# Five-layer attention kernel: projection pieces cut in halves and placed at other points between the first layer and the second cross layer

## The chip, the cores and the metric

The kernel runs on all 8 cores of one Trainium2 chip. Each core computes one batch element and exchanges nothing with the others. The metric is the device time of the slowest core, in microseconds (us); lower is better. The engines of a core are TensorE (PE, with its weight loads as PEld), VectorE (DVE), ScalarE (ACT), GpSimd (POOL) and SyncE (SP, which here only issues DMAs). Each engine works through its own list of instructions in the order written; semaphores hold it back where it needs another engine's result.

## The reference, cut to what matters

Everything is fp32, with 128 positions per core (the input x is 128 x 256, the context too). Four layers follow each other; this change concerns the first three attention stages:

```
# layer 0: attention of 16 heads over z1ss with u1ss added in, over the feature axis
x = attn_out + z1ss
x = (x - mean(x)) * rsqrt(var(x) + 1e-5)
# layer 1: grouped-query attention, 32 query heads of 8, 8 key/value heads, context = ctx
q = x @ Wq + bq ; k = ctx @ Wk + bk ; v = ctx @ Wv + bv
x = layernorm(softmax(q k^T / sqrt(8) + mask) v @ Wo + bo + x)
# layer 2: two cross attentions of 16 heads of 128, each over ctx and one learnt key/value, then an MLP
x = x + cross_attention(layernorm(x), ctx, wq1, wk1, wv1, wo1, ...)
x = x + cross_attention(layernorm(x), ctx, wq2, wk2, wv2, wo2, ...)
# layer 3: self attention, cross attention, MLP
```

The keys `ctx @ wk` and values `ctx @ wv` of both cross attentions in layer 2 depend only on the context, so they can be computed at any time before they are used.

## The kernel before, in words

Nothing is scheduled by a planner: the order of every engine's work is written out by hand in `build_program`, one function per engine (`e` is the engine). A helper such as `l1.pe_transposes(e, 3)` emits one engine's part of a step; its partners on the other engines are called in their own lists.

The keys and values of the two cross layers are cut into 16 **pieces** (`CrossKeysValues`, `kv`). An even piece makes keys of four heads: 8 matmuls 128x128 on TensorE (line 956 before), then 4 activations on ScalarE that add the bias (L967). An odd piece makes 512 columns of values: 2 matmuls 128x512 (L952), then one addition on VectorE (L979), which also needs a row of biases that GpSimd prepares (`pool_rows`, L1000). The trace counts each fp32 matmul twice, so a key piece shows as x16 and a value piece as x4. Each piece has a weight chunk of 512 KB in a ring of 15 slots; the piece's end frees the slot for a later chunk, in the order of the table `RELEASED`.

Each matmul result goes to one of eight PSUM banks (`scores0`, `scores1`, `probsT0`, `probsT1`, `context`, `output`, `project`, `filler`). `g.claim(e, bank, evacuated)` makes TensorE wait until the bank's last result has been read. Before the change pieces 7 to 11 all use `filler`; the others alternate between `filler` and `project`.

The pieces stand between the steps of other layers. Pieces 0 to 3 are in the last steps of layer 0 (`L0_PIECES`), 4 to 6 between its closing sum and the queries of layer 1 (`L1_BEFORE`), 7 to 11 inside layer 1, 12 and 13 ahead of the transposes of the first cross layer's norm, 14 and 15 ahead of those of the second (`L2_BEFORE`).

The path of layer 0's end: `output(7)` (L376) adds the last product, VectorE adds x (`dve_sum`, L520), TensorE transposes the sum (`pe_sum`, L410), VectorE normalises it (L536), TensorE makes the queries (`pe_queries`, L691) and transposes back (`pe_back`, L419).

Layer 1 works in 8 blocks r of four heads, four blocks per half m. Per block: scores (L704, four at once), mask and maximum on VectorE (`dve_max`, L843), for odd blocks a subtraction on GpSimd (`pool_shift`, L911), the exponential on ScalarE (`act_exp`, L794 and L797), four transposes (`pe_transposes`, L719), a copy on ScalarE for even and on VectorE for odd blocks (L809, L854). After four blocks, `pe_attend` (L734), a copy, `pe_back` (L748), `dve_normalise` (L870 and L872), `pe_context` (L755); at the end `pe_output` (L762 and L765) and the norm on VectorE.

`keep_warm` (L199) runs matmuls whose result nobody uses: 3 and 2 in layer 1's tail (`WARM_L1_TAIL`), and 4 ahead of the second cross layer's norm (`WARM[1]`).

The cross layers begin with the norm's transposes (L604), the normalised hT on ScalarE and VectorE (L609, L615), and two steps of queries (L1046) into `filler` and `project`, then the residual (L627) and the first scores (L1058).

## Time and profile before

| | us |
|---|---|
| median of 3 runs | 233.2 |
| lowest and highest | 230.74, 234.82 |
| the profiled execution | 231.8 |
| its span, slowest core (core 1) | 228.9 |
| spans of the 8 cores | 223.9 to 228.9 |

The span runs from a core's first to its last instruction; the profiled execution's own time lies 2.9 us above the slowest core's span. Times inside the profile count from the start of core 1's span. Core 1's mean granted clock was 0.970, where three cores had 1.000.

### The profile page before, as it was taken

The page shows a single profiled execution, that of the slowest core. Times are in us where ns is not written, and L with a number is a line of the kernel's source. Part 1 is how long each engine was busy: PE and PEld are TensorE (multiplying, and loading weights), DVE is VectorE, ACT ScalarE, POOL GpSimd, SP SyncE. Part 2 cuts the span into 40 slices and gives each one's busy share as a digit, 9 for nine tenths or more (in the row PEclk, how much of TensorE's full clock was granted, in tenths as well). Part 3 has the DMA queues.
Part 4 walks back from the last instruction along what each step waited for, and adds up shares of the span by engine and source line. Part 5 has one row for each costly group of instructions (what it writes and reads, how often), then busy time and mean ns, then how long its engine had stood idle before and what let it go on. Part 6 is the DMA issues. An engine that isn't in the chain of part 4 may idle for free.

```text
span 228.9 us, 3963 instructions; the slowest of 8 cores (223.9 to 228.9 us)
## 1 busy us (share of the span) xinstructions
PE 207.2 (91%) x1402; PEld 167.5 (73%) x1402; DVE 106.7 (47%) x355; ACT 103.6 (45%) x340; POOL 43.0 (19%) x66
## 2 busy tenths in 40 slices
PE   7999999999989789697999899999986999799985
PEld 6877767786748365475998788997775858579784
DVE  0068777757534565436233432334422276458310
ACT  2155555556312475512875215854362237128450
POOL 1011113254108177001222100322000000000000
PEclk9999999999999999999999999999999589967999
DMA  6999999999988997323500016999300000000000
GB/s 154 289 296 347 340 214 280 332 331 334 346 298 281 284 316 243 95 87 104 177 0 0 3 47 227 291 328 325 161 3 0 0 4 0 0 0 3 0 0 23
DMA packets 9954, 37.54 MB, mean 164 GB/s; under 512 B 1104, under 2 KB 1616, under 8 KB 9296
## 3 DMA queue, kind: packets, MB, share of 16 engines
q1 hardware_dynamic: 9648, 35.20, 48.8%
q0 software_dynamic: 288, 2.10, 2.6%
q8 instruction: 11, 0.18, 0.3%
q14 instruction: 7, 0.06, 0.1%
HBM read 37.16 MB, written 0.13 MB: 163 GB/s over the span
## 4 chain that ended last, share of the span: by engine, by line
PE 71%; DVE 11%; ACT 8%; issue 6%; DMA 2%; POOL 2%; DVEq 0%; POOLq 0%
PE output L1090 6%; PE project L315 6%; PE filler L956 5%; PE filler L1046 3%; PE filler L325 3%; PE project L1046 3%; PE output L1229 3%; PE scores L1058 3%; PE filler L952 2%; ACT work L443 2%; PE scores L338 2%; PE context L1077 2%; DMA rows_and_weight_ring<-in_first 2%; PE context L366 2%; PE project L952 2%
## 5 line engine op out<-in xcount | busy, mean ns | idle before, releaser
L443 ACT ACTIVATE work<-scores,stats 128x256 f32<-128x256 f32 x32 | 14.9, 477 | 15.2 <-DVE stats L486 15.2
L578 POOL TENSOR_TENSOR stats<-stats,minus_half 128x1 f32<-128x1 f32 x7 | 3.8, 541 | 74.1 <-DVE stats L574 74.1
L956 PEld LDWEIGHTS filler<-ctxT,rows_and_weight_ring 128*128 128x128 f32 x128 | 15.3, 192 | 3.0 <-issue 2.7
L1090 PE MATMUL output<-rows_and_weight_ring,l_contextT 128*128 128x256 f32 x64 | 16.7, 388 | 0.8 <-DVE l_contextT L1171 0.6
L315 PEld LDWEIGHTS project<-rows_and_weight_ring 128*128 128x128 f32 x112 | 15.0, 211 | 3.1 <-issue 1.9
L956 PE MATMUL filler<-ctxT,rows_and_weight_ring 128*128 128x128 f32 x128 | 15.7, 276 | 1.3 <-DVE l_values L979 0.9
L1186 POOL TENSOR_TENSOR work<-work,stats 128x256 f32<-128x256 f32 x16 | 9.8, 611 | 37.9 <-DVE stats L1165 37.9
L315 PE MATMUL project<-rows_and_weight_ring 128*128 128x128 f32 x112 | 15.5, 297 | 0.8 <-DMA rows_and_weight_ring<-in_first 0.8
L1143 ACT ACTIVATE work<-scores,stats 128x129 f32<-128x129 f32 x32 | 11.5, 365 | 10.4 <-DVE stats L1161 10.3
L514 POOL TENSOR_TENSOR work<-work,stats 128x512 f32<-128x512 f32 x8 | 8.3, 1039 | 39.5 <-DVE stats L501 39.5
L1407 ACT ACTIVATE masked_scores<-masked_scores,stats 128x128 f32<-128x128 f32 x32 | 10.2, 392 | 11.7 <-DVE stats L1458 11.7
L1090 PEld LDWEIGHTS output<-rows_and_weight_ring,l_contextT 128*128 128x128 f32 x64 | 11.0, 190 | 2.8 <-issue 1.3
L1171 DVE TENSOR_TENSOR l_contextT<-context,rows_and_weight_ring 128x256 f32<-128x256 f32 x14 | 5.9, 424 | 11.0 <-PE context L1077 10.8
L486 DVE TENSOR_REDUCE stats<-scores 128x2 f32<-128x512 f32 x16 | 10.2, 681 | 0.6 <-PE scores L338 0.6
L1161 DVE TENSOR_REDUCE stats<-scores 128x2 f32<-128x258 f32 x16 | 6.8, 423 | 6.3 <-PE scores L1058 6.0
L1046 PE MATMUL filler<-hT,rows_and_weight_ring 128*128 128x128 f32 x64 | 8.6, 277 | 1.2 <-issue 1.2
L967 ACT ACTIVATE l_keysT<-filler,rows_and_weight_ring 128x128 f32<-128x128 f32 x16 | 4.6, 369 | 11.0 <-PE filler L956 10.9
L952 PE MATMUL project<-rows_and_weight_ring,ctxT 128*128 128x512 f32 x20 | 9.4, 593 | 0.0
L967 ACT ACTIVATE work<-filler,rows_and_weight_ring 128x128 f32<-128x128 f32 x16 | 4.6, 368 | 10.4 <-PE filler L956 10.4
L1165 DVE RECIPROCAL stats<-stats 128x2 f32<-128x2 f32 x16 | 2.7, 166 | 14.0 <-ACT work L1143 14.0
L514 DVE TENSOR_TENSOR work<-work,stats 128x512 f32<-128x512 f32 x8 | 8.8, 1097 | 0.3
L1046 PEld LDWEIGHTS filler<-hT,rows_and_weight_ring 128*128 128x128 f32 x64 | 7.8, 191 | 1.6 <-issue 1.6
(228 smaller groups left out, 490.3 us busy)
## 6 DMA issues: line engine op xcount, KB each, us to landing
rows_and_weight_ring<-in_l_v SPq DMA_DIRECT2D x12, 512.0 KB, 16.9
rows_and_weight_ring<-in_l_qk SPq DMA_DIRECT2D x8, 512.0 KB, 13.7
rows_and_weight_ring<-in_l_k SPq DMA_DIRECT2D x8, 512.0 KB, 18.7
rows_and_weight_ring<-in_l_q SPq DMA_DIRECT2D x8, 512.0 KB, 5.5
rows_and_weight_ring<-in_l_o SPq DMA_DIRECT2D x8, 512.0 KB, 7.3
rows_and_weight_ring<-in_l_m SPq DMA_DIRECT2D x8, 512.0 KB, 11.7
l_value_rows<-in_l_rows SPq DMA_DIRECT2D x2, 1024.0 KB, 26.8
work<-in_l_rows POOLq DMA_DIRECT2D x2, 1024.0 KB, 9.7
```

Source lines behind the costliest of these rows:

```text
L315: mm = e.matmul(bank[:, q * D + s * P:q * D + s * P + P], w[:, q, 2 * s + m, :], src[:, s * P:s * P + P], start=m == 0, stop=m == 1)
L443: a = e.activation(self.E[:, n % 3, h, i, :], self.S(h)[:, i, :], ACT.Exp, bias=self.nm[:, n % 3, h, i:i + 1], accum_out=self.sums[:, n % ...
L486: e.tensor_reduce(self.nm[:, n % 3, h, :], self.S(h), AX.X, ALU.max, negate=True)\
L514: e.tensor_tensor(probs, probs, self.rc[:, n % 3, h, :].unsqueeze(2).broadcast_to([P, 2, D]), ALU.mult)\
L952: mm = e.matmul(bank[:, :], g.cT[:, c, :], w[:, c, :], start=c == 0, stop=c == KC - 1)
L956: mm = e.matmul(bank[:, h * P:h * P + P], w[:, c, h * P:h * P + P], g.cT[:, c, :], start=c == 0, stop=c == KC - 1)
L967: a = e.activation(g.l2_k[layer][:, 4 * i + h, 0:P], g.bank[self.bank(n)][:, h * P:h * P + P], ACT.Identity, bias=g.col(f"l2_k{layer}")[:, ...
L1046: mm = e.matmul(bank[:, h * P:h * P + P], w[:, c, (2 * at + h) * P:(2 * at + h + 1) * P], g.hT[:, c, :], start=c == 0, stop=c == KC - 1)
L1090: mm = e.matmul(g.bank["output"][:, 0:D], self.pair(g.l2_cx[:, n % 2, :])[:, h, :], w[:, 2 * at + h, :], start=False, stop=n == NPAIR - 1 ...
L1143: a = e.activation(g.l2_E[:, n % 3, h, :], g.bank[f"scores{n % 2}"][:, h * (P + 1):(h + 1) * (P + 1)], ACT.Exp, bias=self.nm[:, n % 3, h:h ...
L1186: e.tensor_tensor(probs, probs, self.rc[:, n % 3, :].unsqueeze(2).broadcast_to([P, 2, P]), ALU.mult)\
L1407: e.activation(s, s, ACT.Exp, bias=self.nm[:, k, h:h + 1], scale=-1.0).then_inc(self.exp.sem, 1)
```

## The change: what it does

A piece may now be emitted in two halves (`halves`): half 0 waits for the weights and claims the bank, half 1 signals its end. A half is 4 matmuls 128x128 or one matmul 128x512. The same 16 pieces are emitted in the same order, and no matmul of the computation is added or dropped. Their places move; pieces 7, 9 and 11 go to the banks `output`, `scores0` and `context`; the queries of layer 1 are signalled one half at a time and use two banks; the five warming matmuls of layer 1's tail and the four ahead of the second cross layer's norm go. The first half of `pe_back` in layer 1 moves from `filler` to `project` and behind the transposes of block 6. On the other engines the evacuations of the pieces move with them, and GpSimd does its subtractions of blocks 1, 3 and 5 ahead of the bias rows 4.

The core of the diff:

```diff
@@ RELEASED
-            "l2_v03", "l2_k10", "l2_v10", "l2_k11", "l2_v11", "l2_k12", "l2_v12", "l1_b"]
+            "l2_v03", "l2_k10", "l2_v10", "l2_k11", "l1_b", "l2_v11", "l2_k12", "l2_v12"]
@@ Layer1.pe_queries
-        bank = g.claim(e, "context", (self.q, 1))
         for m in range(2):
+            bank = g.claim(e, ("context", "scores0")[m], (self.q, m + 1))
...
+            mm.then_inc(self.q_full, 1)
@@ Layer1.pe_scores
+        e.wait_ge(self.q, m + 1)
         if m == 0:
-            e.wait_ge(self.q, 1)
@@ CrossKeysValues
-        if 7 <= n < 12:
-            return "filler"
-        return ("filler", "project")[n % 2]
+        return {7: "output", 8: "filler", 9: "scores0", 10: "filler", 11: "context"}.get(
+            n, ("filler", "project")[n % 2])
...
+        bank = g.bank[self.bank(n)]
+        for half in halves:
+            if kind:
+                mm = e.matmul(bank[:, :], g.cT[:, half, :], w[:, half, :], start=half == 0, stop=half == 1)
+            else:
+                for h in (2 * half, 2 * half + 1):
...
@@ tables
-L0_PIECES = {6: [0], 7: [1], 8: [2], 9: [3]}
-L1_BEFORE = [4, 5, 6]
-L2_BEFORE = [[12, 13], [14, 15]]
-WARM = [0, 4, 0, 1, 7, 9]
-WARM_L1_TAIL = [3, 2]
+L0_PIECES = {6: [0], 7: [1], 8: [2]}
+WARM = [0, 0, 0, 1, 7, 9]
@@ ScalarE
             l1.act_probs(e, 0)
+            kv.act(e, 6)
             l1.act_exp(e, 2)
-            kv.act(e, 8)
...
@@ VectorE
                 norms[i].dve_normalise(e)
-                for p in L2_BEFORE[i]:
-                    kv.dve(e, p)
                 norms[i].dve_scale(e)
+                if i == 0:
+                    kv.dve(e, 11)
                 norms[i].dve_bias(e)
+                kv.dve(e, 13 + 2 * i)
@@ GpSimd
+            kv.pool_rows(e, 2)
+            kv.pool_rows(e, 3)
+            l1.pool_shift(e, 1)
+            l1.pool_shift(e, 3)
+            l1.pool_shift(e, 5)
+            kv.pool_rows(e, 4)
+            l1.pool_shift(e, 7)
+            for n in range(5, 8):
                 kv.pool_rows(e, n)
```

TensorE from layer 0's last output product to the queries of layer 1, first before and then after. L376 is the product, L410 the transposes of the sum, L956/L957 and L952/L953 the key and value pieces, L691 the queries:

```order
L952 MATMUL project<-rows_and_weight_ring,ctxT 128x512 x2
L366 MATMUL context<-work 64x256 x4
L376 MATMUL output<-work,rows_and_weight_ring 128x256
L410 MATMUL probsT<-rows_and_weight_ring 128x128 x2
L956 MATMUL filler<-ctxT,rows_and_weight_ring 128x128 x8
L952 MATMUL project<-rows_and_weight_ring,ctxT 128x512 x2
L956 MATMUL filler<-ctxT,rows_and_weight_ring 128x128 x8
L691 MATMUL context<-hT,rows_and_weight_ring 128x128 x4
```

After:

```order
L366 MATMUL context<-work 64x256 x4
L953 MATMUL project<-rows_and_weight_ring,ctxT 128x512
L376 MATMUL output<-work,rows_and_weight_ring 128x256
L957 MATMUL filler<-ctxT,rows_and_weight_ring 128x128 x4
L410 MATMUL probsT<-rows_and_weight_ring 128x128 x2
L957 MATMUL filler<-ctxT,rows_and_weight_ring 128x128 x4
L953 MATMUL project<-rows_and_weight_ring,ctxT 128x512 x2
L691 MATMUL context<-hT,rows_and_weight_ring 128x128 x2
L691 MATMUL scores<-hT,rows_and_weight_ring 128x128 x2
```

Half a piece now stands on each side of the last product and of the sum's transposes, and piece 6 has gone behind the scores of layer 1.

TensorE in the tail of layer 1, from the second `pe_attend` (L734) to the first cross layer's queries (L1046/L1048), before and after. L199 is the warming, L748 the transposes of the context, L604 those of the norm:

```order
L734 MATMUL project<-small_probsT,l_values 32x256 x4
L199 MATMUL probsT<-rows_and_weight_ring 128x128 x3
L748 MATMUL scores<-rows_and_weight_ring,l_contextT 128x128 x4
L199 MATMUL probsT<-rows_and_weight_ring 128x128 x2
L755 MATMUL scores<-rows_and_weight_ring,small_context 128x128
L762 MATMUL scores<-rows_and_weight_ring 128x256
L765 MATMUL scores<-rows_and_weight_ring,small_context_normalisedT 128x256 x2
L956 MATMUL filler<-ctxT,rows_and_weight_ring 128x128 x8
L952 MATMUL project<-rows_and_weight_ring,ctxT 128x512 x2
L604 MATMUL probsT<-rows_and_weight_ring,normalised 128x128 x2
L1046 MATMUL filler<-hT,rows_and_weight_ring 128x128 x4
L1046 MATMUL project<-hT,rows_and_weight_ring 128x128 x4
```

After:

```order
L734 MATMUL project<-small_probsT,l_values 32x256 x4
L957 MATMUL filler<-ctxT,rows_and_weight_ring 128x128 x4
L748 MATMUL scores<-rows_and_weight_ring,l_contextT 128x128 x4
L953 MATMUL context<-rows_and_weight_ring,ctxT 128x512
L755 MATMUL scores<-rows_and_weight_ring,small_context 128x128
L762 MATMUL scores<-rows_and_weight_ring 128x256
L765 MATMUL scores<-rows_and_weight_ring,small_context_normalisedT 128x256 x2
L953 MATMUL context<-rows_and_weight_ring,ctxT 128x512
L957 MATMUL filler<-ctxT,rows_and_weight_ring 128x128 x8
L953 MATMUL project<-rows_and_weight_ring,ctxT 128x512
L604 MATMUL probsT<-rows_and_weight_ring,normalised 128x128 x2
L953 MATMUL project<-rows_and_weight_ring,ctxT 128x512
```

Halves of pieces 10 and 11 stand where the warming was, and the second half of piece 13 stands behind the norm's transposes.

VectorE at the same norm, before and after. L595 normalises, L615 makes its half of hT, L979/L981 adds the biases of a value piece, L621 adds the residual's bias:

```order
L595 TENSOR_SCALAR normalised<-rows_and_weight_ring,stats 128x128 x2
L979 TENSOR_TENSOR work<-project,work 128x512
L615 TENSOR_SCALAR hT<-probsT,rows_and_weight_ring 128x128
L621 TENSOR_TENSOR rows_and_weight_ring<-rows_and_weight_ring,bias_rows 128x256
```

After:

```order
L595 TENSOR_SCALAR normalised<-rows_and_weight_ring,stats 128x128 x2
L615 TENSOR_SCALAR hT<-probsT,rows_and_weight_ring 128x128
L981 TENSOR_TENSOR work<-context,work 128x512
L621 TENSOR_TENSOR rows_and_weight_ring<-rows_and_weight_ring,bias_rows 128x256
L981 TENSOR_TENSOR work<-project,work 128x512
```

The evacuation of piece 13 has moved from ahead of hT to behind the bias, and that of piece 11 stands between.

## Rows read from the trace of the kernel before

**Rows 1.** The page: busy time, share of the span, instructions
```profile
PE 207.2 (91%) x1402; PEld 167.5 (73%) x1402; DVE 106.7 (47%) x355; ACT 103.6 (45%) x340; POOL 43.0 (19%) x66
```

**Rows 2.** The cores: span and mean granted TensorE clock
```profile
core 1: 228.9 us, clock 0.970
...
core 3: 224.3 us, clock 1.000
```

**Rows 3.** Busy time by stretch, core 1; columns as the heading line says
```profile
core 1: us, PE busy (x) PEld busy (x) DVE busy (x) ACT busy (x) POOL busy (x), PEclk, DMA share, GB/s
...
62.00:109.00 47.00, 39.85 (x254) 26.65 (x251) 23.04 (x104) 18.69 (x57) 15.40 (x18) 1.00 0.67 215
109.00:132.80 23.80, 23.07 (x166) 21.00 (x165) 8.03 (x24) 13.31 (x55) 4.89 (x8) 1.00 0.12 42
```

**Rows 4.** What TensorE waited for, 62 to 109 us: total, times, longest
```profile
PE probsT L719 <- ACT masked_scores L794: 1.3, 2, 1.0
PE filler L956 <- DVE l_values L979: 0.9, 1, 0.9
PE output L734 <- DVE small_probsT L854: 0.9, 1, 0.9
...
PE scores L755 <- DVE small_context L872: 0.3, 1, 0.3
```

**Rows 5.** TensorE in time order, layer 0's end to cross layer: start, length
```profile
62.35 1.09 PE L352 MATMUL probsT<-rows_and_weight_ring,work 128*128 128x128 f32 x8
...
67.14 0.70 PE L376 MATMUL output<-work,rows_and_weight_ring 128*128 128x256 f32 x2 [0.53 <-DVE work L508]
68.41 0.44 PE L410 MATMUL probsT<-rows_and_weight_ring 128*128 128x128 f32 x2 [0.58 <-DVE rows_and_weight_ring L520]
...
75.89 0.70 PE L704 MATMUL scores<-l_masked_keysT,l_queriesT 32*128 32x512 f32 x2 [0.64 <-ACT l_queriesT L783]
...
97.33 0.64 PE L734 MATMUL output<-small_probsT,l_values 128*32 128x256 f32 x8 [0.87 <-DVE small_probsT L854]
...
98.33 0.94 PE L199 MATMUL probsT<-rows_and_weight_ring 128*128 128x128 f32 x6
...
101.11 1.03 PE L765 MATMUL scores<-rows_and_weight_ring,mall_context_normalisedT 128*128 128x256 f32 x4
...
106.15 0.59 PE L604 MATMUL probsT<-rows_and_weight_ring,normalised 128*128 128x128 f32 x2 [0.51 <-DVE normalised L595]
107.37 1.13 PE L1046 MATMUL filler<-hT,rows_and_weight_ring 128*128 128x128 f32 x8 [0.64 <-issue]
...
109.67 0.61 PE L1058 MATMUL scores<-l_keysT,work 128*128 128x129 f32 x4
```

**Rows 6.** TensorE in time order, between the two cross layers
```profile
132.80 1.95 PE L956 MATMUL filler<-ctxT,rows_and_weight_ring 128*128 128x128 f32 x16
134.59 1.89 PE L952 MATMUL project<-rows_and_weight_ring,ctxT 128*128 128x512 f32 x4
136.31 1.05 PE L199 MATMUL scores<-rows_and_weight_ring 128*128 128x128 f32 x8
137.20 0.38 PE L604 MATMUL probsT<-rows_and_weight_ring,normalised 128*128 128x128 f32 x2
138.13 1.13 PE L1046 MATMUL filler<-hT,rows_and_weight_ring 128*128 128x128 f32 x8 [0.55 <-issue]
```

**Rows 7.** ScalarE in time order: first exponential of layer 1, piece 8's evacuation
```profile
78.14 1.28 ACT L794 ACTIVATE masked_scores<-masked_scores,stats 128x128 f32<-128x128 f32 x4 [2.30 <-DVE stats L843]
...
83.99 1.12 ACT L967 ACTIVATE work<-filler,rows_and_weight_ring 128x128 f32<-128x128 f32 x4
```

**Rows 8.** VectorE in time order: the two cross layers' norms
```profile
106.27 0.68 DVE L979 TENSOR_TENSOR work<-project,work 128x512 f32<-128x512 f32 x1
106.87 0.40 DVE L615 TENSOR_SCALAR hT<-probsT,rows_and_weight_ring 128x128 f32<-128x128 f32 x1
...
134.49 0.73 DVE L595 TENSOR_SCALAR normalised<-output,stats 128x128 f32<-128x128 f32 x2 [0.65 <-POOL stats L578]
```

More of the change, by code:

```diff
@@ L741, in pe_back @@
         e.wait_ge(self.cu_dve, 1)
-        bank = g.claim(e, ("filler", "scores0")[m], (self.ctx, m + 1))
+        bank = g.claim(e, ("project", "scores0")[m], (self.ctx, m + 1))
         for h in range(4):
@@ L780, in act_queries @@
         e.wait_ge(self.qb, 1)
-        e.wait_ge(self.q_full, 1)
         for m in range(2):
-            a = e.activation(g.l1_q[:, m, :], g.bank["context"][:, m * P:m * P + P], ACT.Identity,
-                             bias=self.scaled_bq[:, m:m + 1], scale=self.SCALE)
-        a.then_inc(self.q, 1)
+            e.wait_ge(self.q_full, m + 1)
+            e.activation(g.l1_q[:, m, :], g.bank[("context", "scores0")[m]][:, 0:P], ACT.Identity,
+                         bias=self.scaled_bq[:, m:m + 1], scale=self.SCALE).then_inc(self.q, 1)
     def act_exp(self, e, r):
@@ L868, in dve_normalise @@
         e.wait_ge(self.b_full, m + 1)
-        bank = g.bank[("filler", "scores0")[m]][:, :].rearrange("p (h c k) -> p h c k", h=4, c=4)
+        bank = g.bank[("project", "scores0")[m]][:, :].rearrange("p (h c k) -> p h c k", h=4, c=4)
         e.reciprocal(self.rc[:, m, :, :], bank[:, :, :, 8]).then_inc(self.rec, 1)
@@ L947, in pe @@
         w = g.weights(self.name(n)).rearrange("p (c n) -> p c n", c=KC)
-        g.wait_weights(e, self.name(n))
-        bank = g.claim(e, self.bank(n), (self.v if kind else self.k, n // 2 + 1))
-        if kind:
-            for c in range(KC):
-                mm = e.matmul(bank[:, :], g.cT[:, c, :], w[:, c, :], start=c == 0, stop=c == KC - 1)
-        else:
-            for h in range(4):
-                for c in range(KC):
-                    mm = e.matmul(bank[:, h * P:h * P + P], w[:, c, h * P:h * P + P], g.cT[:, c, :],
-                                  start=c == 0, stop=c == KC - 1)
-        mm.then_inc(self.full, 1)
+        if 0 in halves:
+            g.wait_weights(e, self.name(n))
+            g.claim(e, self.bank(n), (self.v if kind else self.k, n // 2 + 1))
+        bank = g.bank[self.bank(n)]
[4 more added lines that the diff above has]
+                for h in (2 * half, 2 * half + 1):
+                    for c in range(KC):
+                        mm = e.matmul(bank[:, h * P:h * P + P], w[:, c, h * P:h * P + P], g.cT[:, c, :],
+                                      start=c == 0, stop=c == KC - 1)
+        if 1 in halves:
+            mm.then_inc(self.full, 1)
     def act(self, e, n):
@@ L1543, in _ @@
             for n in range(l0.STEPS):
-                l0.pe_step(e, n, lambda: [kv.pe(e, p) for p in L0_PIECES.get(n, [])])
+                l0.pe_step(e, n, lambda: kv.pe(e, 3, (0,)) if n == 9 else [kv.pe(e, p) for p in L0_PIECES.get(n, [])])
                 if n == K1_STEP:
                     l1.pe_keys_values(e)
+                if n == 9:
+                    kv.pe(e, 3, (1,))
+            kv.pe(e, 4, (0,))
             l0.pe_sum(e)
-            for p in L1_BEFORE:
-                kv.pe(e, p)
+            kv.pe(e, 4, (1,))
+            kv.pe(e, 5)
             l1.pe_queries(e)
@@ L1552, in _ @@
             l1.pe_scores(e, 0)
[L1553 to L1554 removed]
+            kv.pe(e, 6)
+            kv.pe(e, 7, (0,))
             l1.pe_transposes(e, 0)
+            kv.pe(e, 7, (1,))
             l1.pe_transposes(e, 1)
@@ L1610, in _ @@
                     kv.act(e, p)
-            for p in L1_BEFORE:
-                kv.act(e, p)
+            kv.act(e, 4)
             l1.act_queries(e)
@@ L1630, in _ @@
             l1.act_contextT(e)
+            kv.act(e, 10)
             l1.act_context(e, 1)
+            kv.act(e, 12)
             for i in range(2):
-                for p in L2_BEFORE[i]:
-                    kv.act(e, p)
+                if i == 1:
+                    kv.act(e, 14)
                 norms[i].act(e)
@@ L1662, in _ @@
                     kv.dve(e, p)
+            kv.dve(e, 3)
             l0.dve_sum(e)
             l0.dve_norm(e)
-            for p in L1_BEFORE:
-                kv.dve(e, p)
+            kv.dve(e, 5)
             l0.dve_rows(e)
```

54 lines of the change are left out of this document (24 added, 30 removed).

## The prediction

> **What bounds the kernel now.** I read the page's busy times first: TensorE is busy 91% of the span, the others under half [rows 1], so the question is where TensorE stands still. The busy times by stretch answer it. In the first cross layer it is busy 23.07 of 23.80 us, but from layer 0's end to that layer's start only 39.85 of 47.00 [rows 3]: 7.15 us idle. The list of waits spreads these over 11 groups, none above 1.3 us, on ScalarE and VectorE [rows 4]. No DMA is among them. Then the timeline [rows 5, 6] gives every start. Its lengths hold the drain of a group's last matmul, so I work with the distance from one group's start to the next: a key piece takes 134.59 - 132.80 = 1.79 us, a value piece 136.31 - 134.59 = 1.72 [rows 6], halves 0.90 and 0.86.
>
> The stretch also holds work that nobody needs: warming of 0.94 us (three matmuls) in layer 1's tail [rows 5], so some 1.55 for the five there, and 137.20 - 136.31 = 0.89 ahead of the second norm [rows 6].
>
> **The change part by part.** The same 16 pieces stand in the same order, 12 and 13 still mainly ahead of the first cross layer and 14 and 15 ahead of the second, so no work leaves the stretch but the warming. What can be gained is the waits. I walk the new order with the step lengths of before, and give each stage's start before and after.
>
> Layer 0's end. Half of piece 3 now runs behind `context(7)`, so `output(7)` no longer waits, and half of piece 4 covers VectorE's sum. But VectorE must evacuate piece 3 (0.68, as [rows 8] has it for piece 13) ahead of the sum, and this half ends 0.7 later than the context. I get the sum's transposes at 67.8 instead of 68.41 [rows 5]: 0.6 earlier, with 0.9 of piece 4 already done. The norm behind takes the same 3.1 us, over pieces 4b and 5 (2.6), so the queries wait 0.3 and start at 71.0. ScalarE takes them in two signals, but the first scores claim `scores0`, which the second half of the queries used, so they still need both: scores at 72.5 instead of 75.89. Of these 3.4 us, 1.8 are piece 6, which now comes later. **Net 1.6.**
>
> The eight blocks. Let T be the scores' start. The first exponential starts T + 2.25 (78.14 - 75.89) and ends T + 3.5 [rows 5, 7]. TensorE has the scores (1.08), piece 6 (1.79) and half of 7 (0.86) till then, T + 3.7: no wait. First transposes, other half, second transposes, second scores (0.45 + 0.86 + 0.45 + 1.08) bring it to T + 6.6, without a wait for a bank, since 7 now sits in `output` and VectorE takes all four maxima in a row. Block 2 is the weak spot: ScalarE has put piece 6's evacuation (1.12 [rows 7]) ahead of its exponential, which ends near T + 7.4. **One new wait, 0.9.** Behind it blocks 3 to 7 each find their exponential ready, by 0.1 us in block 3 and 0.3 to 1.4 in the others, because pieces 8 (1.79) and 9 and 10a (halves) stand between. That puts the second `pe_attend` at 88.8. It was at 97.33 [rows 5]; of these 8.5 us, 10b and 11 (2.6) are still to do, so 5.9 net so far.
>
> The tail. The halves 10b (0.90) and 11a (0.86) replace warming of about 1.4 in steps, hide the copies and the normalisation, and need a bank each that has been read long before. The last product L765 starts at 92.7 instead of 101.11: 8.4 earlier, with half of 11 (0.86) left, 7.5 net.
>
> The norm. Its chain is the same, 106.15 - 101.11 = 5.0 us. TensorE has 11b, 12, 13a (0.86 + 1.79 + 0.86) under it, as it had 12 and 13; both orders wait half a microsecond. Behind the transposes 13b fills the 0.64 us that stood idle there [rows 5], and hT is 0.6 earlier since no evacuation stands ahead of it [rows 8]. Queries 0 start at 99.1. But queries 1 claim `project`, from which VectorE reads piece 13 only after hT's half, piece 11 and the bias: 0.4 + 0.6 + 0.4 + 0.7 behind the transposes. **A second new wait, 0.5.** First scores of the cross layer at 101.8 instead of 109.67: 7.8 us earlier, nothing left over.
>
> A matmul behind a wait takes some 0.07 us more to start (1.13 for a query step behind a wait); for about six waits that remain I take off 0.4: **7.4.**
>
> Between the cross layers: `normalised` is ready at about 134.9 to 135.2 [rows 8], TensorE gets to the transposes after 1.79 + 0.86 at 135.45, no wait. They take 0.3, 15b fills 0.86, queries at 136.65 instead of 138.13 [rows 6]: the 0.89 of warming and 0.6 of wait, **1.5**. The evacuation of 15 ends just as queries 1 want the bank, within 0.1.
>
> DMA at nothing: each weight chunk is freed as the piece that used it ends, and all these ends move earlier. The reordered `RELEASED` entry moves `l1_b` ahead of piece 11; `l1_b` is freed by the output product, which stands ahead of 11b, so SP is not held. If this cover were gone, TensorE would wait for cross layer weights, which no row of the waits shows today. GpSimd at nothing: `pool_shift` 5 goes ahead of bias row 4, which is needed first by piece 9's evacuation near 86.5.
>
> Unknown from the trace: a value piece opened in one bank with other groups between its two matmuls. The nearest rows are the whole pieces at 1.72 with no gap inside; a half costs 0.86 if nothing is reloaded, and I bound a seam at 0 below, since no matmul is dropped, and 0.15 above, the drain that shows as 1.89 against 1.72 [rows 6]. Five pieces are opened this way and 16 seams are touched in all: 0 to 1.0 us in sum. I take 0.
>
> **The sum:** 7.4 + 1.5 = 8.9 us. The profiled execution took 231.8, so 222.9. It lies 1.4 under the median of the runs shown, so I put the median after at **224.3**. A measurement of this kernel can tell about 2% (4.7 us) from no change.
>
> **The rivals.** *The chain of the eight blocks sets the time.* If ScalarE and GpSimd fall behind as in block 2, four more blocks (3, 5, 6, 7) wait 0.9 us each, 3.6 us: a gain of 5.3, time 227.9. For it: ScalarE's margins above are as low as 0.1, and the first half is now compressed. Against: ScalarE was busy only 18.69 of 47.00 us [rows 3], 40%, and still only 47% in a stretch 7.4 shorter. Chance 0.18.
>
> *The waits only change their names.* The change then doesn't do what it says: what stood in front of one bank stands in front of the next, and only the warming's 1.55 + 0.89 goes. 229.4 + 1.4 = 230.8. Against: in the walk no bank but `project` at the cross layer is read late. Chance 0.05.
>
> *The clock falls without the warming.* This is the one that ends slower. The granted clock was 1.00, the 2.4 GHz level, in both stretches [rows 3]; the nine warming matmuls stood in its gaps. At the 1.2 GHz level matmul work takes twice as long. If the first cross layer fell to it, its 23.07 us of work would add up to 23, ending at 247; the gain is cancelled from 8.9 us of work at that level on, and 13.6 make it slower by 2%. Against: every gap left is under 1 us, and real work stands where the warming stood. Chance 0.04.
> The Trainium skill (page "TensorE: Matmul & The Clock Gate", Part 1) also names a peak-current limiter that takes a die to a lower clock once three of its cores run dense matmuls, which would speak against packing this stretch. With all 8 cores in step and TensorE busy at 97%, the first cross layer still shows 1.00 [rows 3], so the trace does not bear this out, and the chance above covers it.
>
> *The last stretch keeps its clock.* Core 1 took 228.9 us at a mean clock of 0.970, core 3 took 224.3 at 1.000 [rows 2], with the same work: up to 4.6 us hang on gaps after the change's reach. Starting that stretch elsewhere can save part of it or cost it. With 3 us saved, 221.3. Chance 0.11.
>
> **How the numbers follow.** The walk has 0.62, own range 222.3 to 226.3 (the seams' 1.0, the margins of 0.1 to 0.5 at five places, and the run-to-run spread). The range for 8 in 10 reaches into the larger and the smaller gain: 220.8 to 229.2. Faster by over 2% means under 228.5: the walk, the last rival and over half of the first, 0.84. Slower by over 2% needs the fallen clock: 0.04. The rest is 0.12.
>
> **What would show it.** In the profile after: the stretch from layer 0's last-but-one transposes to the first scores of the cross layer, 47.3 us now (62.35 to 109.67), takes 39.9; TensorE's idle time in it falls from 7.15 to about 3. The waits on L719 by block 2 (0.9) and on `project` by the cross layer's second queries (0.5) appear; those on L979, L854, L872 and for layer 0's sum are gone. From the last output product of the first cross layer to the next layer's queries it is 3.9 instead of 5.3. The cross layers themselves keep their length; if they don't, the clock or the weights' arrival is the reason, and the forecast is wrong there. It is wrong in the middle if blocks 3 to 7 show waits on L794 or L797.

## The result, and the profile after

| | before | after |
|---|---|---|
| median | 232.41 us (4 runs) | 222.68 us (4 runs) |
| lowest and highest | 230.74, 234.82 | 221.32, 223.7 |
| ratio after / before | | 0.96, 95% interval 0.9508 to 0.9692 |
| profiled execution, slowest core's span | 231.8, 228.9 (core 1) | 222.99, 220.8 (core 0) |

Faster by 4%. Measured again on another chip beside another set of runs of before, the ratio was 0.9655 (0.961 to 0.9699). The forecast was 224.3, range 220.8 to 229.2. The medians count every execution; the ratios leave out those in which cores of a die ran slow, as one of the kernel before with 257.75 us and one of the changed kernel with 247.15, where mean clocks fell to 0.81.

Starts on different cores can't be subtracted, because layer 0 ends at other times on each. So I measure distances from one landmark, the last-but-one transposes of layer 0 (L352 at 62.35 in [rows 5]). The timeline of TensorE after, core 0 (start, length, then the group; in brackets the idle time ahead of it and who ended it; lines above 950 have moved by one or two):

```profile
65.49 1.09 PE L352 MATMUL probsT<-rows_and_weight_ring,work 128*128 128x128 f32 x8
...
71.13 0.44 PE L410 MATMUL probsT<-rows_and_weight_ring 128*128 128x128 f32 x2
...
74.30 0.71 PE L691 MATMUL context<-hT,rows_and_weight_ring 128*128 128x128 f32 x4
...
76.01 0.70 PE L704 MATMUL scores<-l_masked_keysT,l_queriesT 32*128 32x512 f32 x2 [0.33 <-ACT l_queriesT L783]
...
83.55 1.18 PE L719 MATMUL probsT<-rows_and_weight_ring,masked_scores 128*128 128x128 f32 x8 [0.75 <-ACT masked_scores L793]
...
92.49 0.64 PE L734 MATMUL output<-small_probsT,l_values 128*32 128x256 f32 x8
...
96.49 1.03 PE L765 MATMUL scores<-rows_and_weight_ring,mall_context_normalisedT 128*128 128x256 f32 x4
...
101.54 0.59 PE L604 MATMUL probsT<-rows_and_weight_ring,normalised 128*128 128x128 f32 x2 [0.52 <-DVE normalised L595]
101.96 1.02 PE L953 MATMUL project<-rows_and_weight_ring,ctxT 128*128 128x512 f32 x2
102.82 1.05 PE L1048 MATMUL filler<-hT,rows_and_weight_ring 128*128 128x128 f32 x8
104.16 1.16 PE L1048 MATMUL project<-hT,rows_and_weight_ring 128*128 128x128 f32 x8 [0.28 <-DVE work L981]
...
105.59 0.61 PE L1060 MATMUL scores<-l_keysT,work 128*128 128x129 f32 x4
```

These answer to [rows 5], and the marks in brackets are all that the profile lists: four waits in this stretch where before had eleven groups. The walk of the prediction can be held against them point by point (before: [rows 5]):

| us behind the L352 transposes | before | forecast | after |
|---|---|---|---|
| transposes of the sum (L410) | 6.06 | 5.45 | 5.64 |
| first scores of layer 1 (L704) | 13.54 | 10.15 | 10.52 |
| second attend (L734) | 34.98 | 26.45 | 27.00 |
| last output product (L765) | 38.76 | 30.35 | 31.00 |
| first scores of the cross layer | 47.32 | 39.9 | 40.10 |

The forecasts are the walk's own starts; only in the last row are its 0.4 us for starts behind a wait already added (39.45 without them). The eight cores show 40.08 to 40.19. The cross layer behind it keeps its length, 21.3 us from its first scores to its last output products before and after. Between the two cross layers, to be held against [rows 6]:

```profile
126.92 1.97 PE L1092 MATMUL output<-rows_and_weight_ring,l_contextT 128*128 128x256 f32 x8 [0.16 <-DVE l_contextT L1173]
128.73 1.95 PE L957 MATMUL filler<-ctxT,rows_and_weight_ring 128*128 128x128 f32 x16
130.51 1.02 PE L953 MATMUL project<-rows_and_weight_ring,ctxT 128*128 128x512 f32 x2
131.38 0.38 PE L604 MATMUL probsT<-rows_and_weight_ring,normalised 128*128 128x128 f32 x2
131.59 1.02 PE L953 MATMUL project<-rows_and_weight_ring,ctxT 128*128 128x512 f32 x2
132.45 1.05 PE L1048 MATMUL filler<-hT,rows_and_weight_ring 128*128 128x128 f32 x8
```

No wait stands behind the first of these lines; from the output products to the queries 132.45 - 126.92 = 5.53 us, where before had 138.13 - 130.99 = 7.14. Saved in all: 47.32 - 40.10 = 7.2, and 1.6, together 8.8 us.

One thing in this profile lies ahead of everything that the change moves. Busy time by stretch, core 0 (the third-last figure is the granted clock):

```profile
20.00:37.00 17.00, 17.00 (x118) 13.10 (x119) 11.77 (x25) 8.91 (x32) 3.12 (x3) 0.83 1.02 281
37.00:62.00 25.00, 24.70 (x194) 18.48 (x190) 18.11 (x38) 12.84 (x46) 10.03 (x12) 1.00 0.99 330
65.50:105.60 40.10, 38.10 (x247) 25.94 (x246) 23.05 (x104) 19.04 (x56) 15.49 (x18) 1.00 0.76 247
```

In this part of layer 0, where the program is that of before, the granted clock stood at 0.81 for 15 us of the 17 with TensorE busy throughout. Cores 0 to 3 show this together from 20.5 to 36 us, cores 4 to 7 from 16 to 25 us and again from about 140 to 148 us, in the second cross layer. The profile of before and the changed kernel's second one have none of it. All four executions of the changed kernel in the table above have mean clocks of at most 0.987 on every core, and those on the other chip reach 1.000, so as far as the runs tell it goes with the measurement and not with the kernel. With a wait of 2.0 us for a weight chunk and the clock of 0.50 behind that wait, it is why L352 starts at 65.49 on core 0. A comparison without it: core 3 had a clock of 1.000 before [rows 2] and in the second profile of the changed kernel, and took 224.3 and 214.9 us. Of these 9.4 us, 0.6 lie ahead of the L352 transposes (61.75 and 61.18), which leaves 8.8 for the change. The medians differ by 9.7 and, on the other chip, by 7.8. The stretch behind the change's reach differs too on the slowest cores, from the second norm's queries to the end: 90.8 us before (core 1) and 88.4 after (core 0), with fewer microseconds at a clock of 0.50; on core 3, without such a fall, 86.7 and 86.8. So part of what the medians show beyond 8.8 can be the rival "the last stretch keeps its clock", which one profile of each kernel can't size.

### The profile page after: what moved, and what is told of

The parts are those of the page before. It is cut to its first block, busy times and chain, and to the rows that moved or that the text cites. A ratio compares the mean times of both kernels' runs of the same rounds, so it can differ in the third digit from the quotient of the medians.

```text
span 220.8 us, 3928 instructions; the slowest of 8 cores (216.8 to 220.8 us)
## 1 busy us (share of the span) xinstructions
PE 204.8 (93%) x1384; PEld 165.9 (75%) x1384; DVE 107.3 (49%) x355; ACT 103.7 (47%) x340; POOL 43.1 (20%) x66
## 4 chain that ended last, share of the span: by engine, by line
PE 68%; DVE 12%; ACT 7%; issue 5%; POOL 3%; DMA 3%; SPq 1%; DVEq 0%; POOLq 0%; ACTq 0%
PE output L1092 6%; PE project L315 4%; PE project L1048 4%; PE filler L325 3%; PE filler L957 3%; PE output L1231 3%; PE scores L1060 3%; DMA rows_and_weight_ring<-in_l_qk 3%; PE filler L1048 3%; PE context L1079 3%; ACT work L443 3%; PE scores L338 3%; PE context L366 2%; PE probsT L352 2%; PE probsT L1069 2%
## 5 line engine op out<-in xcount | busy, mean ns | idle before, releaser
L1092 PE MATMUL output<-rows_and_weight_ring,l_contextT 128*128 128x256 f32 x64 | 17.3, 398 | 0.7 <-DVE l_contextT L1173 0.5
L957 PEld LDWEIGHTS filler<-ctxT,rows_and_weight_ring 128*128 128x128 f32 x128 | 15.5, 192 | 1.9 <-issue 1.7
L957 PE MATMUL filler<-ctxT,rows_and_weight_ring 128*128 128x128 f32 x128 | 16.1, 276 | 0.0
L315 PEld LDWEIGHTS project<-rows_and_weight_ring 128*128 128x128 f32 x112 | 14.5, 205 | 2.1 <-issue 2.1
L315 PE MATMUL project<-rows_and_weight_ring 128*128 128x128 f32 x112 | 14.6, 287 | 0.0
L953 PE MATMUL project<-rows_and_weight_ring,ctxT 128*128 128x512 f32 x20 | 10.0, 598 | 0.0
L514 DVE TENSOR_TENSOR work<-work,stats 128x512 f32<-128x512 f32 x8 | 9.3, 1166 | 0.3
L1048 PE MATMUL project<-hT,rows_and_weight_ring 128*128 128x128 f32 x64 | 8.8, 282 | 0.3 <-DVE work L981 0.3
L352 PE MATMUL probsT<-rows_and_weight_ring,work 128*128 128x128 f32 x64 | 8.9, 283 | 0.0
L1048 PEld LDWEIGHTS filler<-hT,rows_and_weight_ring 128*128 128x128 f32 x64 | 8.0, 193 | 1.0 <-issue 1.0
```

The lines of the kernel that those rows point to most:

```text
L315: mm = e.matmul(bank[:, q * D + s * P:q * D + s * P + P], w[:, q, 2 * s + m, :], src[:, s * P:s * P + P], start=m == 0, stop=m == 1)
L352: mm = e.transpose(bank[:, (2 * h + i) * P:(2 * h + i + 1) * P], self.E[:, n % 3, h, i, j * P:j * P + P], g.ident)
L514: e.tensor_tensor(probs, probs, self.rc[:, n % 3, h, :].unsqueeze(2).broadcast_to([P, 2, D]), ALU.mult)\
L953: mm = e.matmul(bank[:, :], g.cT[:, half, :], w[:, half, :], start=half == 0, stop=half == 1)
L957: mm = e.matmul(bank[:, h * P:h * P + P], w[:, c, h * P:h * P + P], g.cT[:, c, :], start=c == 0, stop=c == KC - 1)
L1048: mm = e.matmul(bank[:, h * P:h * P + P], w[:, c, (2 * at + h) * P:(2 * at + h + 1) * P], g.hT[:, c, :], start=c == 0, stop=c == KC - 1)
```

## The experiments

The first four take the change apart; the next ones follow what they left open; the last ones go on from it. Distances are those of the table above. Four kernels were executed once each, so that only the distances in their profile are read and no time is claimed for them: layer 0's end alone, the norms alone, layer 0's end with the new GpSimd order, and that order alone.

**Warming alone.**

```diff
-WARM = [0, 4, 0, 1, 7, 9]
-WARM_L1_TAIL = [3, 2]
+WARM = [0, 0, 0, 1, 7, 9]
+WARM_L1_TAIL = [0, 0]
```

> The kernel before without its five warming matmuls in the tail of layer 1 and the four ahead of the second cross layer's norm; every piece stays where it was. My theory: in the tail the warming stands mostly inside waits (the copies of the context and the normalisation), so TensorE waits there instead and the stretch from layer 0's last-but-one transposes (L352) to the cross layer's first scores (L1058), 47.3 us before, loses only 0.2 to 0.5 us. At the second norm the normalised values are ready early, so the full 0.9 goes. Sum 1.1 to 1.4 us, 0.5%, with the granted clock at 1.00 in the cross layers. Rival 1 (each warming matmul costs its whole length): 2.4 us. Rival 2 (the warming keeps the clock up): the granted clock in a stretch of layer 1 or a cross layer falls under 1.00 on several cores and the time is equal or longer.

Measured: 229.62 us against 231.21 before, ratio 0.9922 (0.9881 to 0.9963). The stretch took 47.01 us instead of 47.32, as the theory had it. At the second norm 6.62 instead of 7.14: 0.5, not 0.9. There the evacuation of piece 15 stands ahead of hT on VectorE, and with TensorE earlier its wait for hT grew from 0.55 to 0.93 us. The clock stayed at 1.00 in layer 1 and in the cross layers on all eight cores. So removing the warming alone saves 0.8 us, where the rival "the waits only change their names" had 2.4 for it, and rival 2 shows nothing in this kernel. In the changed kernel the warming's places hold halves of pieces, so its share there isn't these 0.8.

**Whole pieces.** The changed kernel with, for piece 4 for example, and likewise for 3, 7, 9, 10, 11, 13 and 15:

```diff
-            kv.pe(e, 4, (0,))
+            kv.pe(e, 4)
             l0.pe_sum(e)
-            kv.pe(e, 4, (1,))
```

> The changed kernel with every piece in one go at the place of its first half: same banks, same order on the other engines, no warming. If the halves are what covers the waits: in layer 0's end the last output product waits again and the whole piece 4 is 0.9 us longer than the wait for the sum it covers, so the queries come 1.5 us later; block 2 of layer 1 waits some 0.6 more; in the tail nothing stands between the second attend and its transposes (0.5) and the whole piece 11 puts the last output product 0.9 later; 13 and 15 leave 0.6 open behind each norm's transposes. The stretch to the first scores of the cross layer takes 43 to 44 us instead of 40.1, and from the last output products of that layer to the second's queries 6.1 instead of 5.5. In all 4 us over the changed kernel, some 226.5 to 227.5, about half of the change's gain. Rival (the new places matter and the halves don't, since TensorE has work at either place): within 1 us of the changed kernel.

Measured: 226.31 us, ratio 0.9826 (0.9768 to 0.9883). On cores at full clock the stretch took 43.2 us and the step between the cross layers 6.25. That is 3.1 and 0.7 over the changed kernel: the halves carry 3.8 of the 8.8. What TensorE waited for in the stretch (core 2; total, times, longest):

```profile
PE probsT L719 <- ACT masked_scores L793: 1.4, 1, 1.4
PE context L691 <- DVE hT L536: 0.9, 1, 0.9
PE filler L1048 <- issue: 0.6, 1, 0.6
PE output L376 <- DVE work L508: 0.5, 1, 0.5
```

Four of the expected places are in it: block 2 (0.6 more), the queries, the gap behind the norm's transposes, and layer 0's last product. By landmark, 1.3 of the 3.1 us lie ahead of layer 1's first scores and 1.7 in the blocks, 0.9 of these because all of piece 10 now stands ahead of the second attend. The tail, for which I had expected 1.4, adds 0.2, and the first norm nothing.

On cores 0 and 3 the stretch took 44.3 and 44.5 us. There the granted clock fell to 0.50 behind the norm's three short waits of 0.51, 0.55 and 0.36 us, and a step of queries took 1.88 us instead of 1.16. Core 0:

```profile
105.40 1.88 PE L1048 MATMUL project<-hT,rows_and_weight_ring 128*128 128x128 f32 x8 [0.36 <-DVE work L981]
```

The other six cores have the same waits and kept 1.00. So the falling clock is a real danger even behind waits this short, here on two cores for 1.1 and 1.3 us; core 0 is the slowest core of this profile, so the time of 226.31 probably holds part of it. This kernel has no warming, but its order differs too, so the run doesn't show that the missing warming is the cause. In the changed kernel's two profiles no core shows a fall between layer 0's end and the second cross layer's queries.

**Layer 0's end alone** (pieces 3 and 4 in halves as in the change, on the kernel before).

> The kernel before with one part of the change: pieces 3 and 4 in halves around the last steps of layer 0, the evacuation of piece 3 right ahead of the sum; pieces 5 and 6 follow whole ahead of the queries as before. By my walk the transposes of the sum come 0.6 us earlier counted from the transposes L352 before them and hold 0.9 of work ahead; the first scores of layer 1, 13.54 us behind those transposes before, come 12.0 to 12.2 behind them, and everything later keeps its length: a gain of 1.4 us. Rival (VectorE's evacuation of piece 3 ahead of the sum eats it): under 0.7 us.

Measured: the first scores stand at 12.22, 1.3 earlier, as expected, on every core. But on core 1, the slowest, the second attend is at 34.92, where before had 34.98, and the cross layer's scores at 47.25. **There the gain was eaten inside layer 1.** By core the cross layer's scores stand between 46.15 and 47.80, from 1.2 us earlier than before to 0.5 later. TensorE's timeline has a wait ahead of block 3's transposes, on the exponential of block 3, 1.45 us on core 1 and 0.33 to 1.98 over the cores; the more of it, the later the scores. The exponential waits for GpSimd, and GpSimd's timeline (core 1) shows for what:

```profile
79.09 1.04 POOL L911 TENSOR_TENSOR masked_scores<-masked_scores,stats 128x512 f32<-128x512 f32 x1 [4.78 <-DVE stats L843]
85.74 1.27 POOL L1004 TENSOR_TENSOR work<-work 128x512 f32<-128x512 f32 x1 [5.61 <-DMA work<-in_l_rows]
86.97 1.04 POOL L911 TENSOR_TENSOR masked_scores<-masked_scores,stats 128x512 f32<-128x512 f32 x1
```

Bias row 4 stands ahead of block 3's subtraction (L911), and it waited 5.6 us for its DMA. GpSimd issues that DMA itself behind layer 0's sum; from the start of the issue to row 4 it took 15.0 to 16.7 us here and 12.7 to 14.1 before, over the eight cores. In the kernel before the same wait is there, 1.3 to 2.7 us by core, and hidden.

**The norms alone** (pieces 13 and 15 in halves, their evacuation behind the bias, no warming at the second norm, on the kernel before).

> The kernel before with one part of the change: pieces 13 and 15 in halves around the two cross layers' norm transposes, their evacuation on VectorE behind the bias, and no warming at the second norm. My theory: at the first norm nothing is gained alone, because the half that fills the 0.64 us behind the transposes is taken from under the norm's chain, which then shows 1.4 us of wait instead of 0.5: the queries stay within 0.1 us. At the second, where the chain is short, the distance from the last output products to the queries falls from 7.14 to 5.6 us: 1.5 us. Rival (every covered wait counts wherever it is): 0.6 at the first norm as well, 2.1 us in all.

Measured: queries at 45.09 (45.02 before), with 1.37 us of wait ahead of the norm's transposes instead of 0.51, and the first scores 0.14 later than before; between the layers 5.54 instead of 7.14. The theory holds: a half that covers the gap behind the transposes is taken from the cover ahead of them, and earns nothing unless another piece comes in its place, as 11b does in the full change.

**The changed kernel with the old order on GpSimd.**

```diff
-            kv.pool_rows(e, 2)
-            kv.pool_rows(e, 3)
-            l1.pool_shift(e, 1)
-            l1.pool_shift(e, 3)
-            l1.pool_shift(e, 5)
-            kv.pool_rows(e, 4)
+            for n in range(2, 4):
+                kv.pool_rows(e, n)
+            l1.pool_shift(e, 1)
+            kv.pool_rows(e, 4)
+            l1.pool_shift(e, 3)
+            kv.pool_rows(e, 5)
+            kv.pool_rows(e, 6)
+            l1.pool_shift(e, 5)
...
```

> The changed kernel with GpSimd's order of before: bias row 4 ahead of the subtraction of block 3, rows 5 and 6 ahead of block 5, row 7 ahead of block 7. Row 4 needs the bias rows of the second cross layer, whose DMA GpSimd itself issues behind layer 0's sum and which land 15 to 16 us later. Theory 1 (my prediction: GpSimd's order costs nothing, it stands beside other work): within 0.3 us of the changed kernel. Theory 2 (formed on the kernel with layer 0's end alone, whose block 3 waited 1.45 us behind this DMA): the subtraction of block 3 can't start before the landing, some 21 us behind the L352 transposes, plus 1.3 for row 4, so block 3's transposes come 5 us later than in the changed kernel, the second attend stands at 31 to 32.5 us instead of 27.0, and the time is 4 to 5 us above the changed kernel, 226.5 to 228.

Measured: 230.13 us, ratio 0.9948 (0.9892 to 1.0004): with this one edit taken back the change gives nothing that can be measured. The stretch took 47.0 to 48.6 us over the cores, 6.9 to 8.5 more than in the changed kernel, and more than I had expected: the second attend stands at 33.9 to 35.5, not at 31 to 32.5. TensorE on core 3:

```profile
85.20 1.11 PE L719 MATMUL probsT<-rows_and_weight_ring,masked_scores 128*128 128x128 f32 x4 [5.22 <-ACT masked_scores L796]
86.11 3.56 PE L957 MATMUL filler<-ctxT,rows_and_weight_ring 128*128 128x128 f32 x16
```

and its busy times there (third-last figure: granted clock):

```profile
80.00:84.00 4.00, 0.00 (x0) 0.00 (x0) 0.52 (x6) 0.00 (x0) 1.77 (x2) 0.83 1.02 333
84.00:88.00 4.00, 2.80 (x13) 2.80 (x14) 1.65 (x10) 2.31 (x7) 4.00 (x5) 0.50 0.43 142
```

TensorE stands still for 5.2 us, and behind it the clock stands at 0.50, the 1.2 GHz level, so that piece 8 takes 3.56 us instead of 1.95. On this core the stretch is 7.4 us longer: 5.2 of wait, and 2.1 because block 3's transposes and piece 8 run at the lower clock. All eight cores show both, with waits of 4.8 to 6.2 us. Here is part of the rival that I had given 4%, the falling clock, but behind a long wait, and for 2 us instead of a whole layer.

**Layer 0's end with the new GpSimd order.**

> The kernel with layer 0's end changed alone, now with the new order on GpSimd as well. It had the first scores 1.3 us earlier, and nothing left of it at the second attend (34.92 us behind the L352 transposes; 34.98 before). If the DMA ahead of block 3's subtraction ate it, the wait of 1.45 us on block 3 goes and the second attend stands at 33.5 to 33.8. If the blocks' chain on ScalarE ate it, 34.9 stays.

Measured: 34.46, between the two. The wait on block 3 is gone, but piece 10 now waits 1.24 us for the evacuation of piece 9, which needs bias row 4. In the kernel before pieces 9 and 10 share the bank `filler`; in the change 9 is in `scores0`. Row 4 doesn't wait for its DMA here but for the subtraction of block 5, behind which it now stands, and all eight cores agree within 0.02. In the changed kernel, where piece 9 has another bank, this wait is absent; no run moves the bank alone.

**The new GpSimd order alone**, on the kernel before.

> The kernel before with the new order on GpSimd alone. Theory: it is no gain by itself but a loss, since piece 9 sits ahead of piece 10 in the same bank: row 4 now waits for the subtraction of block 5 (near 87.4 in the time of before), ends near 88.7 instead of 82.8, and piece 9's evacuation with it, 1.4 us later than before; piece 10 and the copy of block 3 behind that evacuation wait. The second attend stands 36.0 to 36.4 us behind the L352 transposes instead of 35.0. Rival (row 4 has room on GpSimd): 35.0.

Measured: the second attend at 35.79, 0.8 later than before, the cross layer's scores at 48.13 instead of 47.32. The loss is there, smaller than I had it, with the same wait of 1.24 us ahead of piece 10 in place of 0.44.

**The old GpSimd order without the DMA.** This kernel leaves out the load of the second cross layer's bias and learnt rows, and with it that layer's value bias; it serves only to time the wait.

```diff
         e.wait_ge(self.l0.sum, 1)
-        self.loads.l2_rows(e, 1)
...
-        e.wait_ge(self.loads.value_rows[layer], 32)
+        e.wait_ge(self.loads.value_rows[0], 32)
```

> The changed kernel with GpSimd's order of before, but without the DMA of the second cross layer's bias and learnt rows (2 MB), and so without the wait for it; GpSimd and VectorE work on what stands in that memory, all instructions kept, two small memsets at the program's start added. It leaves out the value bias of the second cross layer. If the landing of that DMA is what cost the kernel with the old GpSimd order its 7.2 us, the stretch from the L352 transposes to the first cross scores is back at 40.1 to 40.4 us and the time at the changed kernel's, 221 to 223. If GpSimd's 1.3 to 3.8 us of work ahead of each subtraction is what cost it, the stretch stays above 43 us.

Measured: 221.97 us, ratio 0.963 (0.9576 to 0.9683); the stretch 39.99 to 40.10 us over the eight cores. All of GpSimd's work stood ahead of the subtractions as in the old order, and cost nothing. The load is the cause, and the work isn't. The run takes away the load's traffic and its issue together with the wait; that it is the wait for the landing is read from the trace of the changed kernel with the old order, where GpSimd waits 5.9 to 7.3 us for this DMA ahead of row 4 on the eight cores.

**Three more moves**, each at a wait of the first timeline above:

```diff
@@ ScalarE
             l1.act_exp(e, 0)
+            kv.act(e, 6)
             l1.act_exp(e, 1)
             l1.act_probs(e, 0)
-            kv.act(e, 6)
@@ VectorE
+                if i == 0:
+                    kv.dve(e, 11)
                 norms[i].dve_normalise(e)
                 norms[i].dve_scale(e)
-                if i == 0:
-                    kv.dve(e, 11)
@@ Layer1.pe_queries, and its reader on ScalarE
-            bank = g.claim(e, ("context", "scores0")[m], (self.q, m + 1))
+            bank = g.claim(e, ("context", "probsT1")[m], (self.q, m + 1))
```

> The changed kernel with three more moves, each at a wait that its trace shows: the evacuation of piece 6 on ScalarE between the exponentials of blocks 0 and 1, where ScalarE stands idle for the subtraction (wait of block 2: 0.75 us to about 0.2); the second half of the queries into the bank of the odd transposes, so that the first scores need only the first half (0.33 to 0.05); the evacuation of piece 11 on VectorE in the gap in which it waits for GpSimd's root, ahead of the normalisation (0.28 to 0). My walk: the stretch takes 39.0 to 39.3 us instead of 40.1, the time is 0.9 us under the changed kernel, a ratio of 0.956 to the kernel before. Rival (each wait is followed by another that takes its place, since the exponentials are only 0.1 us ahead): 39.8 to 40.1.

Its partner on the same chip, the changed kernel:

> The changed kernel once more, on the chip of this call, as the partner of the next two. Ratio to the kernel before 0.96, stretch from layer 0's last-but-one transposes to the first cross scores 40.1 us.

Measured: 220.6 us, ratio 0.9602 (0.9557 to 0.9647), the changed kernel beside it 222.05 and 0.9655; the stretch took 40.08 to 40.11 us on the changed kernel's cores, and 38.59 or 38.60 on four of the eight here, less than the 39.0 that I had expected at best. Of the four waits one is left, the 0.5 us ahead of the norm's transposes. But the other four cores took up to 39.69. Core 6, GpSimd and then ScalarE:

```profile
83.61 1.27 POOL L1002 TENSOR_TENSOR work<-work 128x512 f32<-128x512 f32 x1 [2.37 <-DMA work<-in_l_rows]
84.84 1.04 POOL L910 TENSOR_TENSOR masked_scores<-masked_scores,stats 128x512 f32<-128x512 f32 x1
```

```profile
85.91 0.63 ACT L796 ACTIVATE masked_scores<-masked_scores 128x512 f32<-128x512 f32 x1 [1.34 <-POOL masked_scores L910]
```

With the second attend 1.1 us earlier, the landing reaches the one subtraction still behind row 4, that of block 7. The changed kernel had just enough room for it.

**Row 4 behind that one too.**

```diff
-            kv.pool_rows(e, 4)
             l1.pool_shift(e, 7)
-            for n in range(5, 8):
+            for n in range(4, 8):
```

> The kernel with the three moves, and bias row 4 on GpSimd behind the subtraction of block 7 as well. In the kernel with three moves the exponential of block 7 waited 0.38 us for GpSimd on a core where the rows landed late, and the stretch took 38.59 us on one core and 38.72 on another. With no subtraction behind the landing both should take 38.5, 0.1 us at most on the slowest core: the same time as the kernel with three moves, within what can be measured. Rival (piece 9's evacuation now comes late and holds VectorE): the second attend 0.3 to 0.8 later.

And the kernel with three moves beside it:

> The kernel with the three moves once more, as the partner on the same chip. Ratio to the kernel before 0.960, stretch 38.6 to 38.7 us.

Measured: 38.58 to 38.61 us on all eight cores, against 38.58 to 42.78 in the partner's profile, whose core 2 waited 2.4 us for block 7 and had a clock of 0.50 behind that wait. Six more of the partner's cores lie between 38.71 and 39.52. The times can't be told apart: 220.68 us, ratio 0.9564 (0.9521 to 0.9607), and 220.2, ratio 0.9565 (0.9523 to 0.9607). The partner's profile is that of its slowest execution, 224.73 us, so its 42.78 is no measure of a usual run; but what makes core 2 long in it is the late landing, which is what this edit takes out of the path. This last kernel is the one I would keep: over the changed kernel it saves 1.5 us of the stretch, and no subtraction depends on the landing. The intervals of the ratios overlap, so in the time itself the extra gain is only indicated (220.6 against 222.05 us for the kernel with three moves on one chip).

## Why the prediction was right, and which of its steps missed

The mechanism was the waits, and the sum held: 8.9 forecast, 8.8 in the profile (7.4 and 1.5 against 7.2 and 1.6). TensorE's idle time in the stretch fell from 7.15 to 2.0 us, where 3 was forecast. But one step was wrong in a way that only luck kept from mattering, and two smaller errors cancelled in part.

- **Layer 0's end:** scores at 10.15, measured 10.52. The sum came 0.2 later than in the walk, and from the queries to the scores it took 1.71 us (76.01 - 74.30), with a wait of 0.33 in it, where the walk had 1.5.
- **The blocks:** one new wait, at block 2, 0.9; measured 0.75, and no other. The margins of 0.1 held, but the attend came another 0.2 later against the walk.
- **The 0.4 for starts behind a wait:** by the last output product the walk was 0.65 us early (30.35 against 31.00), and so it was at the cross layer's scores. The 0.4, worked out for six waits, covered most of this. Only four waits were left, which by the same rule give 0.3, so the two errors cancelled in part.
- **Tail and norm:** 0.5 of wait ahead of the norm's transposes, measured 0.52. Queries 1 waiting for `project`, 0.5; measured 0.28.
- **Between the cross layers:** 1.5, measured 1.6.
- **The opened pieces:** taken at 0, bound 1.0. Half a value piece takes 0.85 to 0.87 us to the next start in most places, as forecast, and 0.93 to 0.97 in three; one half of a key piece takes 1.00 instead of 0.90. So the seams cost some 0.4 in all at most, which may be part of the 0.65 above; no run separates them.
- **The step that missed is "GpSimd at nothing".** I looked at when row 4 is needed (piece 9's evacuation) and not at when it can start. It waits for a DMA of 13 to 16 us, and the subtractions behind it would have waited too. The reordering on GpSimd is not neutral: without it the ratio is 0.9948. The term came out as nothing only because the reordering was in the change; the forecast of 8.9 held by luck there, since nothing in its working would have told the change with the reordering from the change without it. "No DMA is among them" was true of TensorE's list of waits and misleading, since the DMA stood two engines away and its wait was hidden behind TensorE's lateness. The rival on the blocks' chain was priced at 3.6 us from ScalarE's load; the chain's true danger was this landing, at 6.9 to 8.5.
- **The clock.** I set aside the current limiter of the Trainium skill (page "TensorE: Matmul & The Clock Gate", Part 1), which puts a die at 13/16 of full clock when three of its cores run dense matmuls, because the first cross layer showed 1.00. In the profile after, cores 0 to 3 had 0.81 from 20.5 to 36 us in layer 0. That value fits the rule, and the trace shows it outside the stretches that the change packs. In both profiles of the changed kernel the packed stretch itself stayed at 1.00 on all cores, so there it gave neither gain nor loss to the change. The argument against the other clock rival, that every gap left is under 1 us, was too strong: the kernel with whole pieces lost 1.1 and 1.3 us to the lower clock on two cores, behind waits of 0.36 to 0.55 us.

Not settled: why the time of that DMA grew from 13 to 15 us when its issue hardly moved (the halves shift the freeing of weight slots, and so what shares the DMA engines, but no run separates this), why the clock falls to 0.81 in some executions and not in others, and why it fell to 0.50 behind the same short waits on two cores and not on six.

## What to carry to other kernels

When an engine is made earlier, every wait that its lateness has hidden comes due. Look through the idle times of all engines in the stretch, GpSimd's and the DMA's own above all, for those that end within the gain you expect. Here a hidden DMA wait of 1.3 to 2.7 us on GpSimd, which grows to 5.9 to 7.3 us when TensorE is made earlier, decided between 4% and nothing. Parts of such a change don't add up: layer 0's end alone gave 0.1 us on the slowest core and between -0.5 and 1.2 over the cores, the new GpSimd order alone lost 0.8, and without that order the whole change loses 6.9 to 8.5 of its 8.8. A part that gains nothing alone may be the one that the others need.

Filler work is a budget: a half piece behind a step earns its length only if the wait ahead of that step stays covered. Halves instead of whole pieces were worth 3.8 us here, with at most some 0.4 us of seams against it inside the 8.8.

## What the runs showed of the hardware

Waits of 4.8 to 6.2 us on TensorE were followed by a granted clock of 0.50 on all eight cores (the changed kernel with the old GpSimd order), on core 3 with a key piece of 3.56 us instead of 1.95. So were single waits of 2.0 us (core 0 of the changed kernel's first profile, at 10 us) and 2.4 us (core 2 of the kernel with three moves, run again). A short wait alone doesn't tell: one of 1.98 us left the clock at 1.00 (core 0 of the kernel with layer 0's end alone), and so did 1.37 us on eight cores in the kernel with whole pieces, while in that same profile three waits of 0.51, 0.55 and 0.36 us within 3 us were followed by 0.50 on two cores of eight. The clock can also stand between the two levels, at 0.81, on four cores together, for 15 us on cores 0 to 3 and 9 us on cores 4 to 7 with TensorE busy in layer 0, and return to 1.00 with TensorE as busy.

The 2 MB of bias rows took 12.7 to 18.0 us from the start of their issue to their first use, by core and kernel, where that use waited for them. In the kernel before, the DMA engines of core 1 were busy 0.87 of the stretch from 62.35 to 75.89 us and 0.95 of the next, to 90.04.
